# Two PSUM banks per VectorE instruction, the second expert bias with the tile's weights, and norm and rotations on GpSimd, in a fused retention, scan, attention and expert kernel

**Profile.** How to read it: one execution, slowest core, us unless ns; L and a number is a source line. 1 busy time by engine, 2 the same in 40 slices (tenths; PEclk the granted TensorE clock), 3 DMA queues, 4 the chain that set the end, 5 groups by cost and what they waited for, 6 DMA issues and landing times.

```text
span 4415.6 us, 69125 instructions
## 1 busy us (share of the span) xinstructions
PE 3688.6 (84%) x25264; PEld 2274.9 (52%) x25264; DVE 2981.5 (68%) x8577; ACT 2531.6 (57%) x4739; POOL 1051.6 (24%) x1108
## 2 busy tenths in 40 slices
PE   4878898888888888888888988989898888888865
PEld 3444465545545455455554645555455445445544
DVE  5666666676777776767767676666766777877521
ACT  1434565665566565565655566555666666666642
POOL 0001113122141412213132221412214141322233
PEclk8777898999999898898988889888898999989987
DMA  4000122222222221222222222211222222222234
GB/s 154 1 1 9 56 71 70 66 72 67 66 79 76 76 74 60 77 73 71 80 65 73 65 74 69 83 61 59 73 65 81 70 75 76 69 78 76 89 96 149
DMA packets 212798, 314.28 MB, mean 71 GB/s; under 512 B 23912, under 2 KB 169456, under 8 KB 212336
## 3 DMA queue, kind: packets, MB, share of 16 engines
q0 software_dynamic: 50944, 222.84, 15.6%
q1 hardware_dynamic: 161520, 87.01, 6.8%
HBM read 249.21 MB, written 62.67 MB: 71 GB/s over the span
## 4 chain that ended last, share of the span: by engine, by line
PE 53%; DVE 26%; ACT 12%; issue 4%; POOL 3%; DMA 2%; POOLq 0%; DVEq 0%; ACTq 0%
PE bank L719 11%; DVE neg_max L1198 10%; PE bank L801 9%; PE bank L707 8%; ACT hid L913 4%; PE bank L688 3%; ACT probs L878 3%; POOL y_g L1394 2%; PE bank L541 2%; ACT L913 2%; PE bank L536 2%; PE bank L633 1%; PE bank L566 1%; PE bank L591 1%; PE bank L610 1%
## 5 line engine op out<-in xcount | busy, mean ns | idle before, releaser
L1198 DVE TENSOR_REDUCE neg_max<-bank 128x1 fp32r<-128x512 f32 x2048 | 1311.0, 683 | 514.5 <-PE bank L688 506.8
L878 ACT ACTIVATE probs<-bank 128x512 f32<-128x512 f32 x2048 | 1102.8, 599 | 505.1 <-PE bank L707 493.8
L688 PE MATMUL bank<-Km,Qs 32*128 32x512 f32 x2048 | 688.7, 532 | 160.2 <-DVE neg_max L1198 129.8
L707 PE MATMUL bank<-Qs,Km 32*128 32x512 f32 x2048 | 615.2, 521 | 126.5 <-ACT Qs L872 95.8
L719 PE MATMUL bank<-probs,val 128*32 128x512 f32 x4096 | 663.4, 725 | 1.2 <-ACT probs L878 1.2
L801 PEld LDWEIGHTS bank<-w_rows,hid 128*128 128x128 f32 x3840 | 542.7, 217 | 235.0 <-issue 195.9
L801 PE MATMUL bank<-w_rows,hid 128*128 128x128 f32 x3840 | 602.4, 307 | 5.1 <-ACT hid L913 2.9
L1377 POOL DMA_INDIRECT w_rows<-all_w,w_row_of x240 | 228.6, 952 | 944.0 <-PE bank L801 919.6
L707 PEld LDWEIGHTS bank<-Qs,Km 32*128 32x128 f32 x2048 | 232.8, 191 | 394.8 <-ACT probs L878 158.9
L913 ACT ACTIVATE hid<-bank,w_rows 128x256 f32<-128x256 f32 x960 | 375.6, 481 | 98.7 <-PE bank L789 95.0
L688 PEld LDWEIGHTS bank<-Km,Qs 32*128 32x128 f32 x2048 | 266.4, 194 | 249.1 <-DVE neg_max L1198 205.3
(11 more groups left out here) (270 smaller groups left out, 5671.0 us busy)
## 6 DMA issues: line engine op xcount, KB each, us to landing
xg<-xs SPq DMA_DIRECT2D x240, 128.0 KB, 5.0
ys<-y_sb SPq DMA_DIRECT2D x240, 128.0 KB
x<-in_x SPq DMA_DIRECT2D x16, 256.0 KB, 5.4
xs<-tn,row_of POOLq DMA_INDIRECT x256
y_g<-ys,row_of POOLq DMA_INDIRECT x256
out<-x SPq DMA_DIRECT2D x16, 256.0 KB, 2.4
xs<-x SPq DMA_DIRECT2D x4, 960.0 KB, 14.3
w_rows<-all_w,w_row_of POOLq DMA_INDIRECT x240, 5.2
```

The source lines that it names most:

```text
L688: pe.matmul(for_dve("max", n, t, qt, g)[:], Qs[rows, t % 2, P * qt:P * (qt + 1)], Km[rows, t % 2, :], start=True, stop=True).then_inc(dve_ ...
L707: pe.matmul(for_act("s", n, step, g)[:], Km[rows, t % 2, P * kt:P * (kt + 1)], Qs[rows, t % 2, :], start=True, stop=True).then_inc(act_fil ...
L878: act.activation(probs[:, step % 2, g, :], filled("s", n, step, g)[:], ACT.Exp, scale=SCALE).then_inc(act_freed, 1)
L1198: dve.tensor_reduce(neg_max[:, t % 2, qt, col:col + 1], filled("max", n, t, qt, g)[:], AX_X, ALU.max, negate=True).then_inc(dve_freed, 1)
```

**Old kernel.**

- time, median of three: 4410.97 us
- profiled execution, its own time: 4417.48 us
- its span: 4415.6 us
- granted TensorE clock, mean: 0.886
- TensorE busy: 3688.6 us (84%)
- VectorE busy: 2981.5 us (68%)
- ScalarE busy: 2531.6 us (57%)
- GpSimd busy: 1051.6 us (24%)
- chain that ended last: PE 53%, DVE 26%, ACT 12%, issue 4%, POOL 3%, DMA 2%
- VectorE, the norm for the residual (`z`): 35.5 us
- VectorE, copy of `weT`, addition of the bias: 21.6 us, 22.0 us
- VectorE, six 128x512 products and sums of the scan's second halves: 680 to 692 ns each, 16 times

**Task.**

```
x = x + retention(layernorm(x))              # 16 heads of 8, decayed causal scores, group norm
x = x + block(layernorm(x))
x = x + scan(layernorm(x))                   # complex recurrence over 512 steps, real part kept
x = x + block(layernorm(x))

block(u):                                    # 16 heads of 8, 8 experts, top 2
    h = u + softmax(q k^T / sqrt(8)) v @ w_o + b_o     # q, k, v from layer_norm(u)
    t = layer_norm(h)
    out = h + sum_e we[:, e] * (gelu(t @ w1[e] + b1[e]) @ w2[e] + b2[e])
```

**Modification.** VectorE's ring becomes two slots of two banks. Row maxima and retention diagonals are filled two heads at a time and emptied by one VectorE instruction over 1024 columns; everything else for VectorE uses part of such a slot. Expert outputs go through ScalarE's ring, one half tile at a time. The row of each expert's weights gets the second bias as 128 more columns, GpSimd adds it to the output tile, and the transposes and matmuls that made the weighted bias go. GpSimd also makes the norm of the residual, and one of the two outputs in each rotation of the scan. Weight slots go from three to four and `BURST` from 0.28 to 0.16.

```diff
-WROW = 3 * NHID + HC
-W_SLOTS = 3
+WROW = 3 * NHID + HC + C
+W_SLOTS = 4
-BURST = 0.28
+BURST = 0.16
 def when_routing(r):
...
-             ("g_pick", 0.165), ("g_weigh", 0.185), ("g_weT", 0.205), ("g_bias", 0.225))
+             ("g_pick", 0.165), ("g_weigh", 0.185))
...
-        bank = [ctx.enter_context(nc.psum_tensor(f"bank{i}", [P, T], F32)) for i in range(8)]
-        X, O = bank[6], bank[7]
+        bank = [ctx.enter_context(nc.psum_tensor(f"bank{i}", [P, T], F32)) for i in range(4)]
+        two_banks = [ctx.enter_context(nc.psum_tensor(f"two{i}", [P, 2 * T], F32)) for i in range(2)]
+        X = bank[3]
         act_ring = Ring(bank[0:3])
-        dve_ring = Ring(bank[3:6])
+        dve_ring = Ring(two_banks)
...
 # TensorE
             def row_max(n, t, qt, half):
...
-                for g in (2 * half, 2 * half + 1):
-                    rows = head_rows(g)
-                    pe.matmul(for_dve("max", n, t, qt, g)[:], Qs[rows, t % 2, P * qt:P * (qt + 1)],
-                              Km[rows, t % 2, :], start=True, stop=True).then_inc(dve_filled, 1)
+                dst = for_dve("max", n, t, qt, half)
+                for i in range(2):
+                    rows = head_rows(2 * half + i)
+                    last = pe.matmul(dst[:, T * i:T * (i + 1)], Qs[rows, t % 2, P * qt:P * (qt + 1)],
+                                     Km[rows, t % 2, :], start=True, stop=True)
+                last.then_inc(dve_filled, 1)
...
-            def g_weT(r):
-                pe.wait_ge(g_we, r + 1)
-                dst = for_dve("g_weT", r)
-                for tt in range(TT):
-                    last = pe.transpose(dst[0:NE, P * tt:P * (tt + 1)], we[:, r % 2, tt, :], ident[:])
-                last.then_inc(dve_filled, 1)
-
-            def g_bias(r):
-                pe.wait_ge(dve_freed, dve_ring.count("g_weT", r))
-                by_token(for_dve("g_bias", r), weT, b2[:]).then_inc(dve_filled, 1)
...
             def output(m, s, h):
...
-                    if tile:
-                        pe.wait_ge(y_kept, tile)
-                at = P * h
+                dst = for_act("out", m, s, h)
                 for c in range(HC):
...
-                    last = pe.matmul(O[:, at:at + P], hid[:, tile % 2, c, P * h:P * (h + 1)], w2,
+                    last = pe.matmul(dst[:, 0:P], hid[:, tile % 2, c, P * h:P * (h + 1)], w2,
                                      start=(c == 0), stop=(c == HC - 1))
-                if h == HALVES - 1:
-                    last.then_inc(m_out, 1)
+                last.then_inc(act_filled, 1)
...
 # ScalarE
             def output(m, s, h):
...
-                act.copy(y_sb[:], O[:, 0:TILE]).then_inc(y_kept, 1)
+                act.copy(y_sb[:, C * h:C * (h + 1)], src).then_inc(act_freed, 1)
...
 # VectorE
             def row_max(n, t, qt, half):
-                for g in (2 * half, 2 * half + 1):
-                    col = HR * g + MAX_ROW
-                    dve.tensor_reduce(neg_max[:, t % 2, qt, col:col + 1], filled("max", n, t, qt, g)[:],
-                                      AX_X, ALU.max, negate=True).then_inc(dve_freed, 1)
+                cols = slice(2 * HR * half + MAX_ROW, 2 * HR * (half + 1), HR)
+                dve.tensor_reduce(neg_max[:, t % 2, qt, cols],
+                                  filled("max", n, t, qt, half)[:].rearrange("p (g k) -> p g k", g=2),
+                                  AX_X, ALU.max, negate=True).then_inc(dve_freed, 1)
...
 # GpSimd
+            def s_rot(n, i):
+                if i == 1:
+                    pool.wait_ge(dve_freed, dve_ring.count("s_psi", n))
+                    pool.tensor_tensor(rot_p[0], U[1], cos_t[:], ALU.mult)
+                    link(pool.tensor_tensor(rot_p[1], U[0], sin_t[:], ALU.mult))
+                    pool.tensor_tensor(rot[1], rot_p[0], rot_p[1], ALU.subtract).then_inc(s_rot_in, 1)
...
             def f_normal(n, i):
                 if i == 1:
-                    pool.wait_ge(z_done, n + 1)
-                    pool.tensor_tensor(z[:, n % 2], z[:, n % 2], b_o[:].unsqueeze(1).broadcast_to([P, TT, C]),
+                    zs = z[:, n % 2]
+                    pool.wait_ge(f_normed, n + 1)
+                    if n >= 2:
+                        pool.wait_ge(a_xh, n - 1)
+                    link(pool.tensor_tensor(zs, x[:, slot_of(n)], f_mv[:, :, 0:1].broadcast_to([P, TT, C]),
+                                            ALU.subtract))
+                    link(pool.tensor_tensor(zs, zs, f_small[:, 2, 0:TT].unsqueeze(2).broadcast_to([P, TT, C]),
+                                            ALU.mult))
+                    pool.tensor_tensor(zs, zs, b_o[:].unsqueeze(1).broadcast_to([P, TT, C]),
                                        ALU.add).then_inc(zb_done, 1)
...
                 if tile >= W_SLOTS:
-                    pool.wait_ge(m_out, tile - W_SLOTS + 1)
+                    before = tile - W_SLOTS
+                    pool.wait_ge(act_filled, act_ring.count("out", before // TILES, before % TILES, 1))
...
+            def output(m, s, h):
+                if h < HALVES - 1:
+                    return
+                y = y_sb[:].rearrange("p (h c) -> p h c", h=HALVES)
+                b2 = w_rows[:, (TILES * m + s) % W_SLOTS, 3 * NHID + HC:].bitcast(F32)
+                pool.wait_ge(act_freed, act_ring.count("out", m, s, h))
+                pool.tensor_tensor(y, y, b2.unsqueeze(1).broadcast_to([P, HALVES, C]), ALU.add).then_inc(y_kept, 1)
```

More of the change, by code:

```diff
@@ L295, in build @@
         W = [arena[:, i, :] for i in (6, 7)]
+        rot_p = [arena[:, 9, :], arena[:, 10, :]]
         sig = arena[:, 10, :]
@@ L405, in build @@
         gn_done = sem("gn_done")
-        s_u = sem("s_u")
-        s_h = sem("s_h")
+        s_rot_in, s_summed = sem("s_rot_in"), sem("s_summed")
+        s_h0, s_h1 = sem("s_h0"), sem("s_h1")
         r_done = sem("r_done")
-        f_normed, z_done, zb_done = sem("f_normed"), sem("z_done"), sem("zb_done")
+        f_normed, zb_done = sem("f_normed"), sem("zb_done")
         f_q_hi, f_q_lo, f_k_lo = sem("f_q_hi"), sem("f_q_lo"), sem("f_k_lo")
@@ L420, in build @@
         x_hi, x_lo = sem("x_hi"), sem("x_lo")
-        m_out, y_kept = sem("m_out"), sem("y_kept")
+        y_kept = sem("y_kept")
         y_out = sem("y_out")
@@ L585, in r_pair @@
                     pe.wait_ge(act_freed, act_ring.count("r_spread_k", n, p // 2))
-                two = [for_dve("r_diag", n, 2 * p + i) for i in range(2)]
+                two = for_dve("r_diag", n, p)
                 for kt in range(TT):
@@ L589, in r_pair @@
                     for i in range(2):
-                        rows = head_rows((2 * p + i) % G)
-                        last = pe.matmul(two[i][:, cols], Kr[rows, cols], Qr[rows, cols], start=True, stop=True)
-                        if kt == TT - 1:
-                            last.then_inc(dve_filled, 1)
+                        rows, at = head_rows((2 * p + i) % G), T * i + P * kt
+                        last = pe.matmul(two[:, at:at + P], Kr[rows, cols], Qr[rows, cols], start=True, stop=True)
+                last.then_inc(dve_filled, 1)
             def r_sum(n, t):
@@ L641, in s_psi @@
             def s_psi(n):
+                dst = for_dve("s_psi", n)
                 for i in range(2):
-                    pe.matmul(for_dve("s_psi", n, i)[:], w_psi[:, P * i:P * (i + 1)], aT_r,
-                              start=True, stop=True).then_inc(dve_filled, 1)
+                    last = pe.matmul(dst[:, T * i:T * (i + 1)], w_psi[:, P * i:P * (i + 1)], aT_r,
+                                     start=True, stop=True)
+                last.then_inc(dve_filled, 1)
             def s_phi(n):
[L647 to L653, removed]
+                dst = for_dve("s_phi", n)
+                for tt in range(TT):
+                    last = pe.matmul(dst[:, 2 * P * tt:2 * P * (tt + 1)], aT_r[:, P * tt:P * (tt + 1)], w_phi[:],
+                                     start=True, stop=True)
+                last.then_inc(dve_filled, 1)
             def s_turn(n, i):
-                pe.wait_ge(s_h, 2 * scans(n) + i + 1)
+                pe.wait_ge((s_h0, s_h1)[i], scans(n) + 1)
                 dst = for_act("s_turn", n, i)
@@ L685, in row_max @@
                     pe.wait_ge(act_freed, act_ring.count("f_spread_k", n, t))
-                for g in (2 * half, 2 * half + 1):
-                    rows = head_rows(g)
-                    pe.matmul(for_dve("max", n, t, qt, g)[:], Qs[rows, t % 2, P * qt:P * (qt + 1)],
-                              Km[rows, t % 2, :], start=True, stop=True).then_inc(dve_filled, 1)
+                dst = for_dve("max", n, t, qt, half)
[3 more added lines that the diff above has]
+                                     Km[rows, t % 2, :], start=True, stop=True)
+                last.then_inc(dve_filled, 1)
             def qm(n, t):
-                pe.wait_ge(dve_freed, dve_ring.count("max", n, t, TT - 1, 1))
```

(89 more changed lines are left out.)

32 lines of the change are left out of this document (12 added, 20 removed).

**Outcome.** Run time went down by 3.5%.

The changed kernel takes 4257.24 us (median of four runs, 4251.22 to 4262.04), against 4409.91 us for the kernel before: a ratio of 0.9654, 95% interval 0.9633 to 0.9676. That is 153 us less and inside the forecast range.

What follows compares the result with a forecast made beforehand. TensorE, busy for 84% of the span, was taken to bound the kernel. 4411 us less 117 (bias work) and 93 (waits for VectorE) gave about 4201, forecast as 4205 us; range 4070 to 4330 us.

Steps and rivals of the forecast that it cites:

- VectorE's work: Reductions over 1024 columns, norm, rotations and bias arithmetic: VectorE loses some 350 us, which counts through TensorE's waits, about 93 us gained.
- the bias: Expert-weight transposes (26.3 us), bias matmuls (38.9 us) and the wait for those weights (51.5 us) leave TensorE: 116.7 us gained.
- GpSimd: Additions for norm, rotations and 240 smaller ones add about 400 us to an engine busy for 24%; no cost in the sum.
- the burst: The shorter burst moves work in the order; it was given no term.
- the ring now holds two fills and not three: VectorE's ring: the reason for taking only half of TensorE's 186.4 us of bank waits as gained, about 93 us.
- The strongest way to the other side: Each of 240 tiles loses 0.73 us behind GpSimd's new additions, VectorE waits stay: about 4470 us; slower given 0.08.

**Why the prediction came out right, and on what.**

The forecast was 4205 us and the time 4257 us, with the direction right. But of the four parts that it spoke of (VectorE's work, the bias, GpSimd, the burst) none was right in size, and the main cause was not among its terms.

**The main cause is the fourth bank of VectorE's ring.** This is the ring of PSUM banks that TensorE fills and VectorE empties. The prediction looked at its slots ("the ring now holds two fills and not three") and took that as a loss. Counted in banks the ring grew from three to four, because the expert outputs gave up their own bank. With the outputs moved and their bank given to VectorE's ring, and nothing else changed in the kernel before, the time went to 4236.12 us; with the outputs moved and the bank left idle it was 4411.74 us, the time of before. So the bank by itself is worth 176 us. In the changed kernel, going back to three single banks gave 4482.72 us, and four single banks 4208.93 us.

How it works can be seen in the kernel before (timeline; each row-maximum or score matmul uses 32 rows, and those of different heads run together):

```profile
2046.95 0.49 PE L688 MATMUL bank<-Km,Qs 32*128 32x512 f32 x2
...
2049.46 0.49 PE L707 MATMUL bank<-Qs,Km 32*128 32x512 f32 x2
...
2049.47 0.50 PE L688 MATMUL bank<-Km,Qs 32*128 32x512 f32 x1
...
2050.09 2.31 DVE L1316 SCALAR_TENSOR_TENSOR x<-y_g,share,x 128x128 f32<-128x128 f32 x8 [3.94 <-DMA y_g<-ys,row_of]
2052.32 2.48 DVE L1198 TENSOR_REDUCE neg_max<-bank 128x1 fp32r<-128x512 f32 x4
...
2053.06 0.79 PE L688 MATMUL bank<-Km,Qs 32*128 32x512 f32 x1 [3.09 <-DVE neg_max L1198]
...
2054.83 0.79 PE L707 MATMUL bank<-Qs,Km 32*128 32x512 f32 x2
...
2054.84 0.79 PE L688 MATMUL bank<-Km,Qs 32*128 32x512 f32 x2
```

Two score matmuls and one row maximum run together in half a microsecond. The second row maximum of the pair finds all three banks full (two of the pair before it, one of its own partner). VectorE had waited 3.94 us for a DMA and then worked on expert outputs for 2.31 us before it emptied one. The matmul waits 3.09 us, and then runs by itself. With four banks two whole pairs fit. This is a long wait of its kind, not a mean one: the 60 of them in the kernel before make 129.8 us. Counted over the whole trace, 498 of the 2048 row-maximum matmuls ran without the other of their pair when the outputs had moved and the ring kept three banks, and 194 with the fourth. The time in which row-maximum or score matmuls ran fell from 836.9 to 761.0 us, and TensorE's idle time from 716.4 to 637.1 us.

The granted clock of the stretch shown (us of the window, busy time of each engine, then the clock, DMA share and GB/s):

```profile
2049.00:2053.00 4.00, 0.97 (x8) 0.53 (x7) 2.87 (x10) 1.76 (x4) 0.27 (x1) 0.98 0.56 199
2053.00:2057.00 4.00, 3.94 (x17) 1.49 (x17) 3.07 (x6) 1.67 (x3) 2.93 (x4) 0.50 0.59 164
```

TensorE was busy for 0.97 of 4 us, and in the next 4 us, almost all busy, it was granted 0.50 of its speed, 1.2 GHz in place of 2.4. So a broken pair is paid for as a wait, as a matmul that runs alone, and here as a slow stretch after it. Over the changed kernel with three and with four single banks the granted clock was 0.861 and 0.905, with nearly the same idle time (679 and 685 us) and with 437 and 187 split matmuls. The Trainium skill (TensorE: Matmul & The Clock Gate, A second HAM failure mode: psum-queue depth-cycling) tells of a kernel whose stepping through PSUM banks left TensorE small gaps, often enough that its clock swung between its levels. The two clocks are in line with it, but no run here singles such gaps out, so why the clock differs stays open. On the kernel before, with 0.891 and 0.893, the overlap and the waits alone made the difference.

**The shorter VectorE work** (one instruction over 1024 columns in place of two over 512, and work moved away) was to take some 350 us from VectorE, and to give 93 us, half of two waits of TensorE for a free bank. VectorE was busy for only 124.9 us less. The size of one instruction was right (1222 ns measured, 1190 forecast). But reductions that follow one another overlap a little (1311.0 us of busy time for 2048, 640 ns each, though one lasts 683 ns), so all of them together shed 66 us and not the forecast 180. The step that failed outright is from VectorE's busy time to TensorE's waits. The two waits did shrink, by 110 us (129.8 to 71.6 and 56.6 to 4.9). But with the fourth bank alone, and VectorE's instructions as before, they shrink nearly as far, by 106 us (124.4 to 74.8 and 56.4 to 0.4). Emptying each filled pair with two instructions in place of one costs 19 us, and four single banks with the old 512-column instructions beat the pairs with the long ones by 48 us, most of it TensorE's idle time (685 against 728 us). Waiting for VectorE was a matter of room, not of VectorE's speed.

**The bias work** was to give 117 us: 65 us of matmuls and a wait of 51.5 us. Put back, it costs 57 us, and its matmuls last 56.7 us there. The wait was counted as gained, but TensorE's idle time is no longer with it (724.4 us) than without (728.2 us). In the changed kernel the score matmuls wait 31.2 us for ScalarE's copies of the expert outputs, each of which waits until the tile before it has had GpSimd's addition and is stored; with the bias back on TensorE this is 0.6 us. The wait for the norm that stands ahead of the bias in the routing grew from 10.0 to 137.4 us, but that is not the wait of the bias come back, since it is 129.4 us with the bias put back. The fourth bank alone brought it to 70.2 us on the kernel before, and with the old burst in the changed kernel it is 69.5 us.

**GpSimd's share** was counted as free. With the norm and the rotations back on VectorE the kernel took 4226.19 us, 31 us less. VectorE shed 101 us of work (35.5 of the norm, 6 x 16 x 0.69 of the rotations), but was only 23 us less busy, since its other instructions got slower beside a busy GpSimd: the routing's norm lasted 597 ns in place of 348 (68.6 us in all in place of 36.8), and the rotations that stayed and the sums of expert outputs stretched too. The Trainium skill (SBUF — State Buffer, SBUF: two separate sides) says that the two engines share one pair of ports, and that whoever comes second waits for the whole instruction of the other, if VectorE's instruction either runs in a two-port mode or has two inputs in SBUF while GpSimd's reads SBUF. The four norm instructions that took 3.14 us beside three rotations of GpSimd, and 1.11 us elsewhere in that trace, are in line with it.

**The burst** got no term. With its old length of 0.28 the changed kernel took 4138.1 us, so the new order costs 119 us. This was the largest loss, and nothing in the rows that were read would have given it. TensorE idles 89 us longer in the new order (728.2 against 639.5 us) and is busy for 37 us longer. GpSimd's cost depends on it: with the old burst, and the same work on GpSimd, the routing's norm lasts 339 ns again. What that work costs in the old order was not run.

The strongest way to the other side, low parts late behind GpSimd's additions, did not happen: in the changed kernel TensorE waited for them twice, 19.7 us in all, and 15.2 us with the bias back on TensorE and no such additions.

Added up from the changed kernel: ring with pairs -225 us (4482.72 to 4257.24), bias -57, burst +119, GpSimd +31, together -132 of the measured -153 us. The missing 20 us are not accounted for: the parts act on each other, and the fourth weight slot was not tried alone. The forecast gains, 210 us in all, were too large by some 130 us (57 and 19 us in the runs). The gain of the ring, 225 us with those 19 in it, and the losses of 150 us stood in no term. What these leave, a gain of some 55 us, and the 20 us not accounted for made up for more than half of the error. That the time came within 52 us of the forecast is luck.

**What to carry to other kernels.**

When a group of small matmuls that should run together feeds a ring of banks, count the banks against the group: with three banks for pairs the second of a pair can be held back alone, and a bank that another stage holds for itself may be worth more there (176 us here) than a faster consumer. A wait on an engine that runs in order is gained only if no other wait on that engine takes its place, so put back or remove one part at a time before believing its term. When several parts change together, also time the one that only reorders: here it hid 119 us of the gain.

**What was not expected of the hardware.**

- A granted clock can carry a gain that no idle time shows: with three and with four banks TensorE idled 679 and 685 us, and was busy 3803.8 and 3521.7 us for the same matmuls at 0.861 and 0.905. By the ratio of the two clocks alone 3803.8 us would become some 3620 us (an estimate from these numbers), so about 100 us of the 282 are not the clock. The row-maximum and score matmuls, fewer of them split from their pair, ran for 803.6 us in place of 918.9.
- VectorE's instructions between SBUF tiles stretched beside GpSimd's additions and products (its rotation products lasted 680 to 692 ns in the kernel before, and 1012 and 1494 ns in two groups of the changed kernel), while its reductions out of PSUM did not (1.23 us beside GpSimd, 1222 ns in the mean).
